# Positions fetched to 121 partitions instead of 128

### What does this kernel compute?

```python
# x: 64 x 256 x 256, ctx: 64 x 120 x 256, H = 16 heads of HD = 16, NK = 5 points per head and query
K = ctx @ Wk.T + bk; V = ctx @ Wv.T + bv; Qp = layernorm(x) @ Wq.T + bq
off = (Qp @ Woff.T + boff)                       # one offset per head, point and query
loc_x = mod(ref + off + loc, 119)                # a fractional position in the context
ix = ((loc_x / 119 * 2 - 1 + 1) * 120 - 1) / 2
sk = 0.5 * ((1 - dx) * gather(K, floor(ix)) + dx * gather(K, floor(ix) + 1))   # sv likewise from V
attn = softmax(Qh / sqrt(HD) . sk); ctx_out = attn . sv
x = x + ctx_out @ Wo.T + bo
x = x + top-2-of-8 experts(layernorm(x))         # dense products, weighted by the router
```

### What was edited?

The destination of a fetch is cut to its first 121 partitions, with the source's repeat count to match. ScalarE's two passes take 121 partitions, and the gather's products contract over 121 rows, those of the `clip_d` units too. The number of fetches, passes and products is as before.

```diff
+ROWS_USED = S2 + 1
 def fetch(b, u):
     ...
     clip_free(sp, b, u)
-    sp.dma_start(clip_of(b, u), bass.AP(units_ix.tensor, (b.par * POS + GH * ROW_UNITS.index(u)) * Q, [[0, P], [1, GH * Q]])
+    sp.dma_start(clip_of(b, u)[0:ROWS_USED, :], bass.AP(units_ix.tensor, (b.par * POS + GH * ROW_UNITS.index(u)) * Q, [[0, ROWS_USED], [1, GH * Q]])
                  ).then_inc(fetched[place(b, u) % CR], 16)
 def relu(b, u):
     ...
-    nc.scalar.activation(clip_of(b, u), clip_of(b, u), ACT.Relu, bias=rowc(R_RAMP), scale=-1.0
-                         ).then_inc(relu_done, 1)
+    own = clip_of(b, u)[0:ROWS_USED, :]
+    nc.scalar.activation(own, own, ACT.Relu, bias=rowc(R_RAMP)[0:ROWS_USED, :], scale=-1.0).then_inc(relu_done, 1)
 def cap(b, u):
     ...
-    nc.scalar.activation(clip_of(b, u), clip_of(b, u), ACT.Relu, bias=1.0, scale=-1.0).then_inc(cap_done, 1)
+    own = clip_of(b, u)[0:ROWS_USED, :]
+    nc.scalar.activation(own, own, ACT.Relu, bias=1.0, scale=-1.0).then_inc(cap_done, 1)
 def gather(b, u):
     ...
-                              dkv[b.par][:, 32 * h:32 * h + 32], clip_of(b, u)[:, j * Q:(j + 1) * Q],
+                              dkv[b.par][0:ROWS_USED, 32 * h:32 * h + 32],
+                              clip_of(b, u)[0:ROWS_USED, j * Q:(j + 1) * Q],
                               start=True, stop=True)
```

### What did one profiled run look like?

The page is one execution under the profiler, slowest core; times in us unless marked ns, Lnnn a source line. Parts: engine busy times, 40 slices in busy tenths (PEclk is TensorE's granted clock), DMA queues, the critical chain, the costliest instruction groups (busy, mean ns, idle before and its releaser), DMA issues.

```text
span 404.3 us, 10290 instructions; the slowest of 8 cores (396.8 to 404.3 us)
## 1 busy us (share of the span) xinstructions
PE 347.4 (86%) x3054; PEld 222.0 (55%) x3054; DVE 329.9 (82%) x728; ACT 276.4 (68%) x384; POOL 203.7 (50%) x191
## 2 busy tenths in 40 slices
PE   2436978988888899999999999999989997989794
PEld 2215335544445566665566556656755664756563
DVE  2268889989899899899999969889988787898553
ACT  0117899999699879787969769988999961211110
POOL 2013066425735576295735825791477645648313
PEclk9985899999999999999999999999999998999979
DMA  5446869468556944648566656756666600110000
GB/s 166 137 147 156 320 203 310 155 231 233 185 156 184 240 183 120 212 137 223 167 163 238 199 150 215 221 138 223 196 203 221 205 12 2 38 28 27 1 28 27
DMA packets 29502, 64.69 MB, mean 160 GB/s; under 512 B 6918, under 2 KB 15910, under 8 KB 29448
## 3 DMA queue, kind: packets, MB, share of 16 engines
q1 hardware_dynamic: 28634, 64.01, 51.1%
q10 hardware_dynamic: 814, 0.02, 0.1%
HBM read 60.16 MB, written 2.49 MB: 155 GB/s over the span
## 4 chain that ended last, share of the span: by engine, by line
PE 54%; issue 15%; DVE 14%; ACT 6%; DMA 5%; POOL 3%; ACTq 1%; DVEq 1%; SPq 0%; POOLq 0%
PE expert_ps L1743 14%; PE gather_ps L1581 11%; PE spread_ps L1562 3%; DVE prod_v L1249 3%; PE misc L1636 3%; PE spread_ps L1743 3%; PE misc L1603 3%; PE misc L1679 3%; PE misc L1622 3%; PE expert_ps L1738 3%; PE misc L1695 2%; DMA clip_r<-units_ix 2%; DMA boff_sb<-in_boff_col 2%; DVE gathered L1195 2%; ACT clip_r L921 2%
## 5 line engine op out<-in xcount | busy, mean ns | idle before, releaser
L921 ACT ACTIVATE clip_r<-clip_r,cons 128x1024 f32<-128x1024 f32 x96 | 108.6, 1149 | 4.3 <-DMA clip_r<-units_ix 4.2
L927 ACT ACTIVATE clip_r<-clip_r 128x1024 f32<-128x1024 f32 x96 | 100.1, 1056 | 0.9
L847 POOL TENSOR_TENSOR sum_v<-sum_v,prod_v 128x512 f32<-128x512 f32 x56 | 73.1, 1315 | 32.2 <-DVE prod_v L1249 31.9
L1099 DVE TENSOR_SCALAR clip_d<-spread_ps 128x1024 f32<-128x1024 f32 x64 | 77.9, 1218 | 6.6 <-PE spread_ps L1562 6.4
L1581 PE MATMUL gather_ps<-clip_r,dkv 128*32 128x256 f32 x768 | 57.8, 390 | 5.2 <-ACT clip_r L927 3.7
L839 POOL TENSOR_TENSOR gathered<-gathered,q_x 128x512 f32<-128x512 f32 x24 | 30.8, 1288 | 55.5 <-ACT gathered L938 48.3
L1743 PE MATMUL expert_ps<-we_hi,mx_lo 128*128 128x512 f32 x104 | 52.1, 501 | 0.0
L1562 PE MATMUL spread_ps<-pos,spread 128*128 128x256 bf16 x256 | 39.8, 279 | 8.9 <-DVE clip_d L1099 8.4
L1249 DVE TENSOR_TENSOR prod_v<-misc,gathered 128x512 f32<-128x512 f32 x56 | 38.3, 683 | 7.6 <-PE misc L1603 6.8
L1743 PE MATMUL expert_ps<-we_hi,mx_hi 128*128 128x512 f32 x104 | 42.0, 404 | 0.0
L1743 PE MATMUL expert_ps<-we_lo,mx_hi 128*128 128x512 f32 x104 | 42.0, 404 | 0.0
(11 more groups left out here) (148 smaller groups left out, 661.7 us busy)
## 6 DMA issues: line engine op xcount, KB each, us to landing
clip_r<-units_ix SPq DMA_DIRECT2D x96, 512.0 KB, 5.0
x_sb<-in_x SPq DMA_DIRECT2D x8, 256.0 KB, 5.8
gathered<-in_we SPq DMA_DIRECT2D x4, 512.0 KB, 9.0
stream<-in_x SPq DMA_DIRECT2D x8, 256.0 KB, 4.8
out<-stream SPq DMA_DIRECT2D x8, 256.0 KB, 3.3
ctx_sb<-in_ctx SPq DMA_DIRECT2D x8, 120.0 KB, 5.5
pr_part<-pr_parts SPq DMA_DIRECT2D x24, 40.0 KB, 1.9
wkv_sb<-in_wkv SPq DMA_DIRECT2D x1, 512.0 KB, 7.4
```

Source lines behind the costliest of these rows:

```text
L847: nc.gpsimd.tensor_tensor(s, s, prod_v[:, (m - HP) % VB, :], ALU.add).then_inc(sum_v_done[m % HP], 1)
L921: nc.scalar.activation(clip_of(b, u), clip_of(b, u), ACT.Relu, bias=rowc(R_RAMP), scale=-1.0).then_inc(relu_done, 1)
L927: nc.scalar.activation(clip_of(b, u), clip_of(b, u), ACT.Relu, bias=1.0, scale=-1.0).then_inc(cap_done, 1)
L1099: nc.vector.tensor_scalar(clip_of(b, u), spread_ps[:, :], 0.0, 1.0, ALU.max, ALU.min).then_inc(bound_done, 1)
```

### What were the times without the change?

| | before |
|---|---|
| time, median of 3 | 408.08 us (408.05 to 413.04) |
| profiled execution, its time / span of the slowest core | 405.87 / 404.3 us |
| spans of the 8 cores | 396.8 to 404.3 us |
| busy: TensorE / VectorE / ScalarE / GpSimd | 347.4 / 329.9 / 276.4 / 203.7 us |
| DMA, mean over the span | 160 GB/s, 64.69 MB |

### What was expected?

TensorE, VectorE and ScalarE were taken as nearly full, with unchanged work; fetches on 11 DMA engines would land late, adding some 25 us of waits, half absorbed, so about 12 us over 408: 420 us, range 407 to 436.

### What happened to the run time?

Run time went up by 3.3%.

| | before | after |
|---|---|---|
| time, median | 408.06 us (407.57 to 413.04, 4 runs) | 421.58 us (420.08 to 422.76, 4 runs) |
| after / before | | 1.033, 95% interval 1.029 to 1.038 |
| profiled execution, its time / span of the slowest core | 405.87 / 404.3 us | 422.6 / 421.1 us |
| median span of the cores on each die (cores 0 to 3, cores 4 to 7) | 400.6 and 400.5 us | 411.7 and 409.7 us |
| ScalarE's waits for a fetch to land, mean of the 8 cores | 2.9 us | 15.9 us |

The account below looks back on a forecast made before the run.

Parts of the forecast that it names:

- The engines' own work does not shrink: ScalarE's passes stay at 1149 or 1056 ns, a product at 390 ns, with both counts unchanged; only the fetch changes.
- Rows dealt in equal shares, so 11 engines with 11 rows: Fetch: 121 rows, being 11 times 11, go to 11 DMA engines with 11 rows each; before, 16 with 8.
- The rival, 8 rows to an engine with one engine short: Fetch dealing that would leave the time at 408 us; within 2% had chance 0.37.
- 2.33 us of engine time a fetch, up from 1.69: DMA engines carrying a fetch: 11 rows each take 2.33 us, against 1.69 us with 8 rows each on 16.
- forecast: 224 of 293: The 96 fetches hold their 11 DMA engines for 224 of the 293 us between first and last issue.
- A landing at least 0.64 us later, with queueing up to 2 us behind neighbours: Each fetch lands at least 0.64 us later; those issued three or four at a time queue up to 2 us.
- A third of the 96 fetches late, 25 us of new waits, half of it absorbed, 12 us at the end: ScalarE's waits: 32 fetches late by 0.7 to 1 us, some 25 us; half fills idle time, end moves about 12.
- The other side, six buffers that cover the delay: Fetch buffers hide the later landings, so the time stays at 408 us; within 2% had chance 0.37.

### Why was the prediction right, and which of its sizes were off?

The kernel became 13.5 us slower, 421.58 us against 408.06. The cause, shown: the 121 rows of a fetch were dealt to 11 DMA engines (11 packets under way for 147 us, 11 updates with the data) in place of 16 (79 us, 16 updates), by equal shares 11 rows on each in place of 8, so that transfers landed late, at 8.0 us and not 5.0. With the fetch alone put back to 128 partitions the kernel took 407.81 us (before: 407.77 beside it); with the same 121 rows fetched in two transfers of 112 and 9 it took 407.27; and with 125 rows, dealt to 5 engines, 550.58.

- *The engines' own work does not shrink* held. A pass over 1024 elements per partition took 1147 ns at 121 partitions and 1149 at 128, a product 396 and 390 ns, and with only the fetch put back the time did not differ from before.
- *Rows dealt in equal shares, so 11 engines with 11 rows* was the author's assumption, taken without a row that showed it, and its count of engines held: for 147 us 11 DMA packets (rows) were under way at once, where before 16 were for 79 us, and a fetch's semaphore got 11 updates with the data. The rows of each engine were not counted, nor is a rule for the count of engines shown beyond the counts of rows that were run. The rival, 8 rows to an engine with one engine short, did not happen.
- *2.33 us of engine time a fetch, up from 1.69* is a time that no run shows as such; against an estimate from the run after it was 8% low. A row of 4 KB took 0.231 us in the mean with 121 rows, 0.209 before; 11 of them make 2.54 us, and 96 such fetches hold the eleven engines for some 244 of the 311 us between first and last issue (forecast: 224 of 293). The sum held the time of a row fixed.
- *A landing at least 0.64 us later, with queueing up to 2 us behind neighbours* was too small for the typical fetch: the median from issue to landing went from 5.0 to 8.0 us on the slowest cores, 3.0 more, and from 5.2 to 7.4 us as a mean of the 8 cores' medians. The pieces, 0.64 and up to 2, were named, but the late fetches were then put at 0.7 to 1 us.
- *A third of the 96 fetches late, 25 us of new waits, half of it absorbed, 12 us at the end* came out near the measured 13.5 us by two errors that offset each other, so that the nearness is luck in part. On the slowest core ScalarE waited for 17 landings, not 32, and the waits grew by 13.9 us (4.2 to 18.1), not 25. Most of the delay was taken up before it became a wait, by the time a landed buffer used to lie ready (median 4.2 us before, 1.9 after). What did become a wait was not halved: over the 8 cores it grew by 13.0 us in the mean, from 2.9 to 15.9, and the mean span of the cores by 10.8 us.
- *Missing from it*: the delay of the other transfers in the same queue, whose share of the engines was counted but not their landing. The load of the positions for VectorE's units landed after 4.4 us, 2.9 before (mean of the 8 cores' medians). TensorE waited for it for 7.7 us on the slowest core, for nothing on the slowest core before, and three of its landings, 21.7 us, stand in the chain that ended last, against one of a fetch, 10.5 us. On the other seven cores this wait was 0.4 to 3.6 us. The two waits together run from 10.9 us on the core with the shortest span (403.4 us) to 25.8 us on the one with the longest (421.1 us). How much of the 13.5 us came over this path and how much over ScalarE's was not separated by a run.
- *The other side, six buffers that cover the delay*, was a matter of size. With 120 rows fetched, on 15 engines, they covered nearly all of a landing at 6.3 us (408.57 us), but with 121 not one at 8.0 us.

The traces do not number the engines. That the count of packets rests at 11 (147 us), although 96 fetches with a median of 8.0 us to landing were issued within 311 us, some 2.5 under way at a time, agrees with overlapping fetches sharing the same eleven.

### What carries over to other kernels?

Before trimming a transfer's partitions to the rows in use, see on how many engines the smaller count goes: here 120 rows went to 15 engines, 121 to 11 and 125 to 5 (that many packets under way for 96, 147 and 313 us), and the time (408.57, 421.58 and 550.58 us) followed the rows per engine, not the bytes. Where the odd count is needed, two transfers can be tried, as 112 and 9 rows were here (407.27 us, not 421.58); but ask first whether the saved bytes lie on the path at all, for here 4% fewer of them brought no gain that could be measured even when well dealt. The semaphore shows the dealing: in these runs a first update 0.41 to 0.49 us after the issue, with the others from 4.86 us (120 rows), 6.18 (121) and 12.26 (125) on, went with a fetch on fewer than 16 engines, and the updates left, 15, 11 and 5, were the count at which the packets under way rested.

### What was unexpected of the hardware?

The time of a 4 KB packet changed with the count of rows and their dealing, though the bytes hardly changed. As a mean of the 8 cores it was 0.211 us before and 0.216 with the fetch put back to 128 rows on 16 engines, but 0.257 with 120 rows on 15 engines, 0.240 with 112 and 9 rows, 0.227 with 121 on 11, and 0.173 with 125 on 5. On the slowest cores the median of the first two was 0.159 us, that with the 120 rows 0.246. So 120 rows, 8 on an engine as with 128 rows on 16, kept the queue's engines busier (59.5% against 52.5% with the fetch of 128 rows) with fewer bytes. Why the packets lengthen was not tried.
